# One wait for all scatters of an expert: on TensorE's second products of the next expert

### Which function is being tuned?

```python
x = x + jnp.tanh(g_xattn[0]) * _L0_xattn_ref(_layernorm(x, axis=-1), ctx_2048, ctx_2048)
x = x + jnp.tanh(g_ffn[0]) * _L0_ffn_ref(_layernorm(x, axis=-1), L0_ffn_router_weight, L0_ffn_gate_up_proj, L0_ffn_down_proj)
# inside _L0_ffn_ref, T = 2048 tokens of 256, INTERMEDIATE = 128:
logits = x @ router_weight.T
probs = jax.nn.softmax(logits.astype(jnp.float32), axis=-1)
top_v, top_i = jax.lax.top_k(probs, TOP_K)
comb = comb.at[jnp.arange(T)[:, None], top_i].add(top_v)
...
gate, up = jnp.split(x @ w_gu.T, 2, axis=-1)
y = jax.nn.silu(gate) * up @ w_d.T
return (acc + c[:, None] * y, None)
```

### Which lines change?

Before, GpSimd issued the first scatter of expert e as soon as both the indices and that piece were there; the second waited also for ScalarE's rows of expert e+4 (`xt_high`), the third for its weights of e+4 (`w_high`). After, all scatters of expert e stand behind one wait, for the second products of expert e+1 (`y_ps`); the last expert has none.

```diff
                 hold(pool, POOL_H, indexed, e * 2 + 2)
+                if more(i, n + 1):
+                    hold(pool, POOL_H, y_ps, e + 2)
                 for j in range(2):
                     hold(pool, POOL_H, y_weighted, e * NJ + (j + 1))
-                    if j and more(i, n + 4):
-                        hold(pool, POOL_H, xt_high, e + 5)
                     pool.indirect_dma_start(
...
                 if n % 2:
                     hold(pool, POOL_H, y_weighted, e * NJ + NJ)
-                    if more(i, n + 4):
-                        hold(pool, POOL_H, w_high, e + 5)
                     pool.indirect_dma_start(
```

### What did one profiled run look like?

One profiled execution on the slowest core, in us unless ns is written; L12 is line 12 of the kernel. 1 busy time (PEld: TensorE's weight loads), 2 busy tenths in 40 slices (PEclk: granted clock), 3 DMA queues, 4 the chain that ended last, 5 costly groups with the idle time before them and its releaser, 6 DMA issues.

```text
span 752.2 us, 14469 instructions
## 1 busy us (share of the span) xinstructions
PE 552.4 (73%) x4084; PEld 438.7 (58%) x4084; DVE 496.7 (66%) x1345; ACT 437.1 (58%) x911; POOL 366.0 (49%) x441
## 2 busy tenths in 40 slices
PE   0499789889888898663248887788888888785354
PEld 0266556556556665541048786677777787674243
DVE  2578777887888877632667666566666675663487
ACT  4468666776777666451227666566666665676400
POOL 8412155665665544455704555555555555556000
PEclk9999997998999879787569999999899999999589
DMA  6878787787777758112256777777777686742797
GB/s 143 200 195 221 181 233 187 212 207 194 205 207 191 177 144 264 64 64 78 103 157 200 222 215 204 218 203 209 216 227 206 209 232 188 209 140 75 324 407 281
DMA packets 66465, 146.88 MB, mean 195 GB/s; under 512 B 13065, under 2 KB 33567, under 8 KB 64368
## 3 DMA queue, kind: packets, MB, share of 16 engines
q1 hardware_dynamic: 47600, 97.71, 47.2%
q0 software_dynamic: 16208, 45.42, 18.0%
q10 hardware_dynamic: 2608, 3.15, 1.9%
HBM read 90.34 MB, written 60.06 MB: 200 GB/s over the span
## 4 chain that ended last, share of the span: by engine, by line
PE 31%; DVE 23%; ACT 15%; another core or an unknown queue 11%; issue 10%; DMA 6%; POOL 1%; SPq 1%; ACTq 1%; DVEq 0%; POOLq 0%
DVE MX L798 8%; PE ST L1434 6%; PE OX L1451 5%; PE SC L1414 4%; PE SC L1643 4%; ACT PE_T L1338 4%; PE ST L1655 3%; DVE OT L1127 3%; ACT PE_T L1223 3%; DMA out_dram<-OT 3%; ACT WP L1311 2%; PE OX L1655 2%; DVE XTP L1033 2%; ACT XTP L1304 2%
## 5 line engine op out<-in xcount | busy, mean ns | idle before, releaser
L740 POOL DMA_INDIRECT y_rows<-PE_T,IDXE x128 | 134.8, 1053 | 145.1 <-ACT XTP L1304 72.6
L798 DVE TENSOR_REDUCE MX<-SC 128x4 f32<-128x1024 f32 x128 | 154.5, 1216 | 50.7 <-PE SC L1414 45.6
L1223 ACT ACTIVATE PE_T<-ST 128x512 f32<-128x512 f32 x256 | 139.3, 597 | 80.6 <-PE ST L1434 72.3
L686 POOL DMA_INDIRECT x_rows<-XN,IDX x128 | 125.6, 981 | 99.4 <-PE ST L1434 44.2
L1643 PE MATMUL SC<-XTP,WP 128*128 128x320 f32 x768 | 132.3, 322 | 1.0 <-issue 0.9
L1434 PE MATMUL ST<-QC,KP 128*128 128x256 f32 x512 | 115.4, 344 | 11.8 <-ACT PE_T L1223 9.0
L1643 PEld LDWEIGHTS SC<-XTP,WP 128*128 128x128 f32 x768 | 122.1, 201 | 2.4 <-issue 2.2
L1434 PEld LDWEIGHTS ST<-QC,KP 128*128 128x128 f32 x512 | 81.6, 213 | 51.7 <-ACT PE_T L1223 23.6
L1414 PE MATMUL SC<-KP,QC 32*128 32x256 f32 x512 | 62.8, 346 | 53.4 <-DVE MX L798 27.4
L1054 DVE TENSOR_TENSOR PE_T<-SC,PE_T 128x320 f32<-128x320 f32 x64 | 31.4, 491 | 94.6 <-ACT PE_T L1318 84.6
L1629 PE MATMUL ST<-IDENT,XE 128*128 128x128 f32 x256 | 45.9, 291 | 51.8 <-DVE XTP L1033 40.9
(11 more groups left out here) (160 smaller groups left out, 809.9 us busy)
## 6 DMA issues: line engine op xcount, KB each, us to landing
W<-experts_dram SPq DMA_DIRECT2D x64, 384.0 KB
XE<-x_rows SPq DMA_DIRECT2D x64, 288.0 KB
ACC<-y_rows SPq DMA_DIRECT2D x16, 1024.0 KB, 9.8
x_rows<-FILL POOLq DMA_DIRECT2D x16, 576.0 KB
QC<-q_scr SPq DMA_DIRECT2D x56, 128.0 KB
X<-x_rows SPq DMA_DIRECT2D x64, 72.0 KB
k_scr<-KS SPq DMA_DIRECT2D x16, 256.0 KB
q_scr<-QS SPq DMA_DIRECT2D x16, 256.0 KB
```

The costliest lines, as they stand in the source:

```text
L686: pool.indirect_dma_start(x_rows, bass.IndirectOffsetOnAxis(ap=IDX[:, rows, k:k + 1], axis=0), XN2[:, rows, :], None).then_inc(dispatched[ ...
L740: pool.indirect_dma_start(y_rows, bass.IndirectOffsetOnAxis(ap=IDXE[:, n % YS, j:j + 1], axis=0), Y[:, n % YS, j, :], None, bounds_check=T ...
L798: nc.vector.tensor_reduce(MX[:, u // 4].rearrange("p r (j g) -> p j r g", j=2)[:, :, :, group(u) % 4], SC[:, u % 2, :, :].rearrange("p j ( ...
L1223: nc.scalar.activation(PE_T[:, h % EXP_RING, :], ST[:, j, :], ACT.Exp, scale=SCALE).then_inc(exp_done, 1)
```

### How long did it take before?

| quantity | value |
|---|---|
| time, median of 3 | 749.2 us |
| profiled execution: time / span | 754.07 / 752.2 us |
| granted TensorE clock, mean | 0.889 |
| PE busy | 552.4 us (73%) |
| DVE busy | 496.7 us (66%) |
| ACT busy | 437.1 us (58%) |
| POOL (GpSimd) busy | 366.0 us (49%) |
| L740, scatter of a 128-row piece, x128 | 134.8 us busy, 1053 ns each; idle before them 145.1 us |
| HBM traffic over the span | 200 GB/s |

### What was predicted before the run?

The loop of TensorE, ScalarE and VectorE, not GpSimd, was taken to set the pace. 749.2 us plus 1.4 at the end gave 750.6, lowered by 0.6 for a slightly smoother loop to 750.0 us, range 743 to 756.

### Faster or slower?

Faster: a run takes 1.2% less time than it did.

The kernel after took 739.42 us (median of 10 runs, 735.27 to 746.74), the kernel before 748.33 us beside it (median of 10, 741.95 to 752.98). The ratio is 0.9878, with a 95% interval of 0.9834 to 0.9922. The change makes the kernel 1.2% faster, where 750.0 us and most likely no change was forecast.

The account below looks back on a forecast made before the run.

Parts of the forecast that it names:

- I expect nothing from it in the loop: Expert loop: scatters move 0.3 us later, 2.3 us earlier or 1.4 us later, inside the buffers' slack, so no change.
- the buffers' slack: Expert loop: GpSimd need only send an expert's results before their buffer comes round, four experts or roughly 19 us later.
- The shifts: Scatters in the loop: even expert's first 0.3 us later, its second 2.3 us earlier, odd expert's first 1.4 us later.
- The 3 us wait of SiLU: ScalarE's SiLU waits about 3 us every second step (69.6 us in 23 waits), unnamed in the profile, taken as TensorE's stream.
- The rival that was named: SiLU's unnamed wait is tied to scatters; shortened 0.25 us in 32 expert pairs, about 742 us; faster by over 0.5%: 0.24.
- The cost at the end: Kernel's end: third expert from the end waits for later second products, so the last scatter slips about 1.4 us, 0.2%.

### Why was the prediction wrong?

The forecast was 750.0 us, with a range of 743 to 756; measured were 739.42 us, beside 748.33 us before.

**The main cause: TensorE's counts come late while GpSimd issues indirect DMAs, and the change moves which of them ScalarE waits for.** A count is TensorE's semaphore increment that tells ScalarE that its products are there. In the expert loop, from the first SiLU of the 64 experts to the last, ScalarE's SiLU stood idle for 66.1 us behind the end of its own products before, and for 42.6 and 34.8 us in two traces of the kernel after; with plain DMAs in place of the indirect ones none of it was left. In the kernel before, 88 of 113 counts that fell due with an indirect DMA in flight, or within 0.6 us of its end, came over 0.3 us late, and 0 of 37 others. With plain DMAs of the same rows' size in place of the scatters the kernel took 662.86 us (ratio 0.8861), the expert loop 211.2 us in place of 295.8, and the late counts were gone; with the scatters issued but nearly no byte written it kept them and gained only 0.7%. Two things aren't parted there: a plain DMA is of another kind, and it holds GpSimd for 0.54 us in place of 0.98 us. In all eight traces ScalarE did the same work in nearly the same busy time, so the loop's length goes with its idle time. The last five rows are the kernel before with one thing changed: scatters issued with nearly no row written; a memset of GpSimd of 1 us ahead of every second expert's third scatter; only the new wait added; only the old waits dropped; plain DMAs in place of the scatters.

```
kernel                          loop us  ScalarE idle us  ScalarE busy us
before                           295.8      104.3           191.5
after                            281.2       89.0           192.2
after, second trace              290.9       98.3           192.6
scatters without bytes           282.4       90.6           191.8
pause in the run of five         281.3       92.4           188.8
added wait alone                 282.0       89.4           192.6
old waits dropped, none added    322.7      131.1           191.6
plain DMAs                       211.2       17.8           193.4
```

The table shows where the time is, not why; and its rows are single executions, so those of one kernel differ by 9.7 us.

Before, a pair of experts repeated one pattern: the even expert's first scatter closed up behind the odd one's three and the second of the expert before it, five in a row (26 of 34 runs), and the even expert's first products finished inside that run, so SiLU waited some 3 us in 23 steps. After, the even expert's pair of scatters has breaks around it more often (14 runs of five, 23 of two or three). SiLU's idle time fell from 84.0 to 56.6 us (55.9 us in the second trace). Waits of ScalarE for transposed rows and results took some of it back, and its idle time in all fell by 15.3 us, the loop by 14.6 (6.0 and 4.9 us in the second trace). Late counts did not go away: of the first products' counts 27 came over 1 us late before and 24 after. What fell is the part of their lateness that SiLU had to wait out.

**"I expect nothing from it in the loop" is the step that failed.** The forecast put the loop at no change, since the scatters move by only 0.3 to 2.3 us. In its place the traces show SiLU's idle time 27 to 28 us shorter, ScalarE's in all 6 to 15 us and the loop 5 to 15 us, and the median of the kernel fell by 8.9 us. The step was argued from the buffers' slack: a scatter may go out late without holding up the reuse of its buffer. That is so, but the slack was the wrong question. It left out that a scatter's issue can hold up engines that never read its buffer. The shifts were worked out rightly from the trace before, but for two small ones: the odd expert's scatter and the third from the end were given 1.4 us where the rows give 1.3 (527.63 - 526.32 and 688.61 - 687.34). By how much each scatter moved in the kernel after was not measured; the pattern of the runs did change.

**The 3 us wait of SiLU was put down to TensorE's stream.** In the kernel before the matmuls that SiLU needed had ended at 519.52 and SiLU started at 522.95. The trace before showed this: a producer long done and a consumer idle, released by nothing that the profile names. That row deserved to carry the forecast.

**The rival that was named came nearest.** It said that the unnamed wait is tied to the scatters and that shortening it gives about 742 us; the kernel took 739.42 us. The tie is what the runs showed. That its figure came near is in part luck: it counted 0.25 us for each of 32 pairs of experts, and the trace shows steps into even experts 53.4 us shorter in sum and those into odd ones 38.9 us longer, in an execution that is one of several.

**The cost at the end was right in sign and too small.** A cost of 1.4 us was forecast, because the third expert from the end has to wait for later second products. Between the last SiLU and the end of the last scatter the time grew from 10.1 to 13.1 us, by 3.0 us (11.9 us in the second trace of the change), because GpSimd reached the end with scatters still queued: that expert's first one started 3.2 us after the last SiLU, where before it was 0.15 us.

**The two parts of the change.** With the added wait alone the ratio was 0.9953, with the old waits dropped and nothing added 1.0414, with both 0.9878 and 0.9886. So dropping the old waits costs 4% without the new one and seems to bring some 0.7% with it; this 0.7% is a difference between sessions, and the intervals of the added wait alone and of the repeated change overlap. Where the free scatters lose was seen: SiLU stood idle for 118.6 us, 88.6 us of it behind the end of its own products. Why exactly the new order is best of these isn't settled. A memset that broke the run of five cut SiLU's unnamed wait from 69.6 to 10.5 us and gave 48.3 us to the copy of the transposed rows, with no gain (0.9983). It also kept VectorE busy for 208.4 us of the loop in place of 188.8, so it doesn't tell what a break in the run is worth by itself. That the length of the runs doesn't predict the time is shown by the other runs: 26 of five with a loop of 295.8 us, 28 with one of 322.7.

### What carries over to other kernels?

When a consumer starts microseconds after its producer's work is done and the profile names no releaser, lay the moments of the semaphore counts beside both, and look at what the other engines were issuing then. In a loop that TensorE feeds, treat each indirect DMA on GpSimd as something that may delay its counts: try to issue fewer of them, try plain DMAs where the rows allow it, and tune where they fall by measuring, since the same scatters, placed in three ways in one session, took from 736 to 771 us. Slack in a buffer tells only that a transfer may be late, not that its time of issue is free.

### What was unexpected of the hardware?

- The count of TensorE's first products arrived up to 4.4 us after their matmuls had ended, before and after, while GpSimd issued indirect DMAs of 128 rows (0.97 to 1.75 us each). Held counts arrive together, mostly 0.5 to 1.1 us after the end of one of them. In the seven traces with scatters 551 of 796 counts due with one in flight were over 0.3 us late, and 7 of 252 others. The ends of matmuls are modelled in the profile; with plain DMAs SiLU started 0.10 us behind them. The matmuls themselves are mostly not held up: the median of twelve first products was 1.92 us beside scatters and beside plain DMAs, though 20 of 64 took over 2.0 us before, where the granted clock was lower too, and 2 of 64 with plain DMAs.
- The bytes are not needed for it: with nearly no row written, 78 of 121 such counts were late.
- With plain DMAs from the same engine at most 1 of 125 was late, at 0.54 us of GpSimd each and 300 GB/s in the loop.
- The Trainium skill, page "SBUF — State Buffer", section "Who interferes with whom", knows contention between VectorE and GpSimd over a shared pair of ports, and says that "PE and ACT never wait on anyone". For the run of matmuls this trace agrees in the main (a median of 1.92 us both ways). The section is about ports and doesn't speak of the counts behind the matmuls. Whoever reads its sentence as one on them is misled: one came 3.35 us late in the stretch shown, ScalarE waited for it, and here the measurement decides.
- TensorE's granted clock in the loop was 0.94 of full speed before, 0.96 and 0.92 in the two traces after, 0.89 with the old waits dropped and 1.00, the 2.4 GHz level throughout, with plain DMAs, where TensorE was idle for 0.3 us in sum (52.3 before). Idle time in sum doesn't order the others: 0.99 with 47.6 us idle in the run with the pause, 0.93 with 41.4 us with the added wait alone. How much of each gain is the clock's was not parted.
